# Scores of half the lags on TensorE, unfolded by VectorE, and a second normalization summed on ScalarE

## The chip, the cores and the metric

The kernel runs on one core of a Trainium2 chip. The metric is device time in microseconds (us) of one execution. TensorE (PE in the profile, PEld for its weight loads) multiplies, VectorE (DVE), ScalarE (ACT) and GpSimd (POOL) work element by element, SyncE (SP) issues the DMA transfers. All five run their own lists of instructions and meet at semaphores. Before the change the median of three runs is 552.41 us (552.38 to 552.47).

## The reference, cut to what matters

```python
# x, ctx: (8, 256, 1024); heads of 128 columns, but every column is handled by itself
q = layernorm(x); k = v = ctx
corr = ifft(fft(q, axis=L) * conj(fft(k, axis=L))).real     # 256 lags for every column
w, idx = top_k(corr over lags, 11); w = softmax(w)
attn[pos] = sum_i w[i] * v[min(idx[i] + pos, 255)]
x = x + tanh(g_xattn) * attn
h = layernorm(x)
x = x + tanh(g_ffn) * (h @ W.T + b + ((h @ A.T) * probs) @ B)
```

## The kernel before

A batch's 256 rows are held as 128 pairs: row i and row 255 - i stand beside each other in one partition, so that sums and differences of the pairs ("folds") halve every Fourier transform. A unit is half a batch: 512 columns on all 256 rows, 16 units in all. The expert matrices A and B are folded into W once, in 16 steps called `prepare_weights`, that are spread over the first 150 us.

For unit u the steps are these. ScalarE takes the row sums and squares of x (`row_sums`, `row_squares`, once for each batch), GpSimd makes scale and shift of them (`query_scales`), ScalarE normalizes (`normalize_queries`), GpSimd folds (`fold_queries`, `fold_values`). TensorE transforms queries (`query_spectra`, into `tq_ps`) and values (`even_values`, `odd_values`, into `vo_ps`); ScalarE copies the values' spectra to `V`. VectorE multiplies spectra (`score_products`, `score_sums`, into `QX`), and `scores` on TensorE (L268, L269) transforms them back to 256 lags: four tiles of 128 columns, each the sum of two fp32 matmuls that are 256 columns wide. ScalarE copies the result from `tq_ps` to `corr` (`copy_scores`, L504). VectorE finds the eleven greatest (`first_tops`, `top_differences`, `last_tops`), ScalarE exponentiates (`top_exps`, `top_logs`, `all_exps`), VectorE picks (`choose`), GpSimd folds the weights (`fold_weights`). TensorE turns them (`turn_weights`, L278), ScalarE copies them (`copy_weights`, L527), TensorE transforms them (`even_weights`, L283; `odd_weights`, L288), VectorE multiplies with the values' spectra (`even_products`, `odd_products`, `product_sums`), TensorE transforms back (`outputs`, L295) and VectorE adds to x (`add_outputs`).

The second normalization's mean and variance come from VectorE (`layer_stats`, L869, L873). Then, for each row block j of 128 rows: ScalarE normalizes (`normalize_rows`, L551), TensorE turns (`turn_rows`, L303, into `tq_ps`), ScalarE rounds (`round_rows`, L558), VectorE takes the rest (`rest_of_rows`), TensorE multiplies with W (`ffn_rounded`, L316, and `ffn_rest`, L323), VectorE adds (`add_ffn`), SyncE stores. Row block j follows unit j + 3 or so.

The order of the work on every engine is written out by hand, as calls of these steps. From unit 3 on TensorE's list is a loop over k = 3 to 10 (the profile has it from 143.8 to 371.8 us), and after it the last units are written out again. `tq_ps` holds three things by turns: query spectra, scores, turned rows. A wait on `c_evac` (ScalarE has copied the scores) frees it. The blocks of x stand in a ring of four batches, `xr`.

The end of a loop on TensorE reads, in the code:

```python
                scores(k + 2, qp_done, 2 * (k + 3))
                outputs(k, vo_evac, k + 3)
                turn_weights(k + 1, p2o_done, 2 * (k + 1))
                ffn_rest(k - 3)
```

and the next one begins with `even_weights(k)`, `turn_rows(k - 3)`, `even_values(k + 2)`, `odd_weights(k)`.

Of the kernel before, what the change touches and what calls it, by code (L numbers as in the profile page):

```python
# [21 lines left out]
RING = 4  # L22
# [6 lines left out]
QC, QS, OC, OS, IDENT = range(0, 5 * P, P)  # L29
# [3 lines left out]
SC, SS = 0, L  # L33
EC, ES, OSIN, OCOS = range(2 * L, 2 * L + 4 * P, P)
INVERSE = 2 * L + 4 * P


LN1_STEPS, LN2_STEPS = 3, 4
# [5 lines left out]
def build(nc, x, ctx_kv, v_last, g_attn, g_ffn, W, bias, A, B, probs, table, value_table, inverse, out):  # L44
    with ExitStack() as ctx:
# [17 lines left out]

        xr = sb("xr", [P, RING, 2, D])
        qh = sb("qh", [P, 2, HALF])
        scrap = sb("scrap", [P, D], BF16)
# [17 lines left out]
        top_rel, top_exp = (sb(n, [P, TILES, TOPK]) for n in ("top_rel", "top_exp"))  # L84
        top_sum, log_sum, exp_bias = (sb(n, [P, TILES]) for n in ("top_sum", "log_sum", "exp_bias"))
# [5 lines left out]
        minus_mean, row_sq = (sb(n, [P, BATCH, 2]) for n in ("minus_mean", "row_sq"))  # L91
        stats, mv = sb("stats", [P, 2, 2, 2, 6]), sb("mv", [P, BATCH, 2, 2])
        var_eps = [sb(f"var_eps{n}", [P, BATCH, 2]) for n in (1, 2)]
        rstd = [sb(f"rstd{n}", [P, BATCH, 2]) for n in (1, 2)]
        shift = [sb(f"shift{n}", [P, BATCH, 2]) for n in (1, 2)]
        minus_half = sb("minus_half", [P, 2])
        g_in, g_t = sb("g_in", [P, 2]), sb("g_t", [P, 2])
# [6 lines left out]
        pB = xr[:, 3, :, :]  # L104
# [9 lines left out]
        ld_v, ld_vl = ([sem(f"{n}{b}") for b in range(BATCH)] for n in ("ld_v", "ld_vl"))  # L114
# [10 lines left out]
        qp_done, qs_done, c_full, c_evac = (sem(n) for n in ("qp_done", "qs_done", "c_full", "c_evac"))  # L125
        top_step, rel_done, top_summed, bias_done, fold_step = (sem(n) for n in ("top_step", "rel_done", "top_summed",
# [5 lines left out]
        stats_done, mv_done, ln2_step, xhat_done = (sem(n) for n in ("stats_done", "mv_done", "ln2_step", "xhat_done"))  # L132
# [14 lines left out]
        def _(sp):  # L147
# [24 lines left out]
            first_rows(0)  # L172
# [34 lines left out]
        def _(pe):  # L207
# [52 lines left out]
            def scores(u, read, count):  # L260
# [184 lines left out]
        def _(act):  # L445
# [219 lines left out]
            for k in range(5, 10):  # L665
# [12 lines left out]
                if k % 2 == 1:  # L678
                    double_last((k + 3) // 2)
# [640 lines left out]
```

## Time and profile before

| | |
|---|---|
| median of three runs | 552.41 us |
| the profiled execution | 554.81 us, of which the span of its instructions is 553.0 us |
| PE busy | 498.4 us, 90% of the span, 1888 instructions |
| DVE busy | 415.9 us, 75%, 771 instructions |
| ACT busy | 238.2 us, 43% |
| POOL busy | 264.9 us, 48% |
| DMA | 37.71 MB, mean 68 GB/s |

The share of busy time is an average over the start (to about 144 us, with the preparation of the weights), the loop (to about 372 us) and the end. The granted TensorE clock is a share of 2.4 GHz; in the loop it is 1.00 throughout.

### The profile page before, as it was taken

Reading aid. Unit: us, or ns where it says so; the run is one execution under the profiler, and the core shown is the slowest. Engines: PE = TensorE matmul, PEld = TensorE weight load, DVE = VectorE, ACT = ScalarE, POOL = GpSimd, SP = SyncE. Lnnn points to the kernel's source line nnn. Section 1 sums busy time; section 2 is a strip of 40 time slices with the busy share of each in tenths; the row PEclk is TensorE's granted clock in tenths of the full one; section 3 lists DMA queues with packets and bytes.
Section 4 is the critical chain, followed back from the end, with each engine's and each line's share of the span. In section 5 each row is a group of like instructions: output and inputs, shape, how many; then the busy total and the mean of one; then the engine's idle time right before and its main releaser. Section 6 shows DMA issues by size and latency. Waiting matters only on the chain.

```text
span 553.0 us, 5687 instructions
## 1 busy us (share of the span) xinstructions
PE 498.4 (90%) x1888; PEld 340.4 (62%) x1888; DVE 415.9 (75%) x771; ACT 238.2 (43%) x349; POOL 264.9 (48%) x237
## 2 busy tenths in 40 slices
PE   0399896897899999999999999999999999979696
PEld 0255462455476767676777776766676767756575
DVE  0149999897989979797979797979796997736410
ACT  3528443653846255634653365535523620410200
POOL 1654927486748373737364645561483810130400
PEclk9999998897999999999999999999999999999699
DMA  7980003033000502040204020312000000000000
GB/s 255 412 329 1 1 0 114 1 114 114 0 1 0 165 27 77 0 183 8 77 0 165 27 76 1 123 68 76 1 38 38 2 19 21 38 39 0 38 39 38
DMA packets 9788, 37.71 MB, mean 68 GB/s; under 512 B 1568, under 2 KB 1568, under 8 KB 8736
## 3 DMA queue, kind: packets, MB, share of 16 engines
q1 hardware_dynamic: 9200, 37.36, 18.3%
q8 instruction: 15, 0.25, 0.2%
q14 instruction: 13, 0.11, 0.1%
q10 hardware_dynamic: 560, 0.00, 0.1%
HBM read 28.97 MB, written 8.39 MB: 68 GB/s over the span
## 4 chain that ended last, share of the span: by engine, by line
PE 79%; DVE 10%; issue 3%; ACT 3%; DMA 2%; POOL 1%; SPq 0%; DVEq 0%; ACTq 0%
PE fo_ps L316 21%; PE fo_ps L323 9%; PE tq_ps L268 5%; PE tq_ps L269 5%; PE vo_ps L295 5%; PE vo_ps L296 5%; PE tq_ps L230 4%; PE fo_ps L219 4%; PE xw_ps L288 3%; PE xw_ps L289 2%; PE xw_ps L278 2%; PE tq_ps L303 2%; DMA prob<-in_value_table 2%; DVE WX L840 2%; PE xw_ps L283 2%
## 5 line engine op out<-in xcount | busy, mean ns | idle before, releaser
L1158 POOL TENSOR_TENSOR prob<-left 128x512 f32<-128x512 f32 x32 | 40.0, 1273 | 114.8 <-DVE left L830 114.8
L316 PE MATMUL fo_ps<-w_hi,xT_r 128*128 128x512 f32 x256 | 87.8, 425 | 2.2 <-ACT xT_r L558 2.2
L316 PE MATMUL fo_ps<-w_lo_r,xT_r 128*128 128x512 f32 x256 | 81.8, 401 | 0.0
L323 PE MATMUL fo_ps<-w_hi,xT_r 128*128 128x512 f32 x256 | 64.6, 404 | 0.0
L316 PEld LDWEIGHTS fo_ps<-w_hi,xT_r 128*128 128x128 f32 x256 | 49.1, 193 | 20.5 <-issue 6.5
L316 PEld LDWEIGHTS fo_ps<-w_lo_r,xT_r 128*128 128x128 f32 x256 | 48.9, 191 | 12.0
L323 PEld LDWEIGHTS fo_ps<-w_hi,xT_r 128*128 128x128 f32 x256 | 47.4, 188 | 12.4 <-issue 1.9
L1147 POOL TENSOR_TENSOR xr<-xr,gbias 128x1024 f32<-128x1024 f32 x16 | 37.8, 2366 | 23.3 <-ACT xhat L551 23.3
L797 DVE MAX8 top<-corr 128x8 f32<-128x256 f32 x64 | 22.5, 413 | 30.9 <-ACT corr L504 30.9
L268 PE MATMUL tq_ps<-inv,QX 128*128 128x256 f32 x128 | 40.3, 398 | 6.0 <-DVE QX L789 5.4
L1118 POOL TENSOR_TENSOR KV<-vt 128x512 f32<-128x512 f32 x16 | 20.4, 1272 | 48.4 <-PE vo_ps L257 36.9
L884 DVE TENSOR_TENSOR xr<-xr,fo_ps 128x1024 f32<-128x1024 f32 x16 | 19.4, 1210 | 31.4 <-PE fo_ps L323 31.4
L504 ACT ACTIVATE corr<-tq_ps 128x1024 f32<-128x1024 f32 x16 | 16.4, 1023 | 59.5 <-PE tq_ps L269 59.5
L269 PE MATMUL tq_ps<-inv,QX 128*128 128x256 f32 x128 | 39.5, 391 | 0.0
L1128 POOL TENSOR_TENSOR KV_r<-KV,KV_r 128x1024 fp32r<-128x1024 f32 x16 | 38.0, 2375 | 2.1 <-ACT KV_r L484 2.1
L520 ACT ACTIVATE prob<-corr,exp_bias 128x256 f32<-128x256 f32 x64 | 27.2, 496 | 25.2 <-DVE exp_bias L824 25.2
L558 ACT ACTIVATE xT_r<-tq_ps 128x1024 fp32r<-128x1024 f32 x16 | 16.4, 1026 | 44.6 <-PE tq_ps L303 44.6
L839 DVE TENSOR_TENSOR WX<-xw_ps,V 128x1024 f32<-128x1024 f32 x16 | 19.5, 1217 | 19.6 <-issue 16.7
L268 PEld LDWEIGHTS tq_ps<-inv,QX 128*128 128x128 f32 x128 | 25.0, 198 | 14.0 <-DVE QX L789 8.2
L295 PE MATMUL vo_ps<-WX,inv 128*128 128x512 f32 x64 | 32.8, 593 | 0.8 <-ACT V L498 0.8
L296 PE MATMUL vo_ps<-WX,inv 128*128 128x512 f32 x64 | 32.7, 592 | 0.0
L527 ACT ACTIVATE WX<-xw_ps,g_t 128x1024 f32<-128x1024 f32 x16 | 17.8, 1115 | 34.4 <-PE xw_ps L278 31.9
(110 smaller groups left out, 1136.7 us busy)
## 6 DMA issues: line engine op xcount, KB each, us to landing
xr<-in_x SPq DMA_DIRECT2D x16, 512.0 KB, 3.9
vt<-in_ctx SPq DMA_DIRECT2D x8, 1024.0 KB, 7.1
out<-xr SPq DMA_DIRECT2D x16, 512.0 KB, 2.6
vl<-in_v_last SPq DMA_DIRECT2D x8, 512.0 KB, 4.6
w_lo<-in_W SPq DMA_DIRECT2D x8, 512.0 KB, 16.1
xr<-in_B SPq DMA_DIRECT2D x1, 1024.0 KB, 12.8
xhat<-in_A SPq DMA_DIRECT2D x1, 512.0 KB, 13.1
gbias<-in_A SPq DMA_DIRECT2D x1, 512.0 KB, 14.2
```

The lines of the kernel that those rows point to most:

```text
L219: last = mm(fo_ps[:, q, :], A_sb[a][:, kd * P:(kd + 1) * P], pB[:, a, q * HALF:(q + 1) * HALF], start=(a == 0), stop=(a == 1))
L268: mm(ps, QX[:, 0, cols], inv[:, SC:SC + L], start=True, stop=False)
L269: last = mm(ps, QX[:, 2, cols], inv[:, SS:SS + L], start=False, stop=True)
L295: mm(vo_ps[:, n, :], inv[:, c0:c0 + P], WX[:, p0, :], start=True, stop=False)
L296: last = mm(vo_ps[:, n, :], inv[:, c1:c1 + P], WX[:, p1, :], start=False, stop=True)
L316: mm(fo_ps[:, q, :], xT_hi[:, k, :], wt[:, k, q * HALF:(q + 1) * HALF], start=(k == 0 and wt is w_hi), stop=False)
L323: last = mm(fo_ps[:, q, :], xT_lo[:, k, :], w_hi[:, k, q * HALF:(q + 1) * HALF], start=False, stop=(k == KD - 1))
L520: nc.scalar.activation(prob[:, t, :], corr[:, t, :], ACT.Exp, bias=exp_bias[:, t:t + 1]).then_inc(exp_done, 1)
L797: nc.vector.max(top[:, t, 0:8], corr[:, t, :]).then_inc(top_step, 1)
L1128: ptt(KV_r[:, 0::2, :], KV[:, 0::2, :], KV_r[:, 1::2, :].bitcast(F32), ALU.subtract).then_inc(kv_lo, 1)
L1147: ptt(x_tile(j // 2, j % 2), x_tile(j // 2, j % 2), gbias[:, :], ALU.add).then_inc(gb_added, 1)
L1158: ptt(prob[:, :, f * P:(f + 1) * P], left[:, :, 0:P], left[:, :, P:L], op).then_inc(fold_step, 1)
```

## The change

**Scores.** The query pairs are taken about another row: row i stands beside row (253 - i) mod 256, with row 254 in the last place. With that centre the lags mirror each other, so that a cosine part and a sine part over 128 lags give all 256: their sum is one half, their difference the other. `scores` now runs eight fp32 matmuls that are 128 columns wide, the cosine part into the first half of `tq_ps` and the sine part into the second, without adding them up in `tq_ps`. ScalarE copies the first half alone to `corr`. A new step on VectorE, `unfold_scores`, subtracts and adds the second half, straight from `tq_ps`. `tq_ps` is free only after it: `turn_rows` and the first `query_spectra` wait on `corr_done` in place of `c_evac`.

**Own copy of x.** As the folds of queries and outputs no longer share their pairs, a second input `xq` holds x in the queries' pairing, 1 MB for each batch, loaded to one buffer (`load_queries`). The ring of x falls from four batches to three, and x itself is needed from `add_outputs` on. `even_weights` keeps the old table under a new name (`WC`, `WS`).

**Second normalization.** `layer_stats` goes from VectorE. ScalarE has `output_sums` and `output_squares` in its place, two passes over 128x1024 for each of a batch's two row blocks. GpSimd's scaling has three small steps in place of four.

**Order.** The lists of all engines are written anew. In the loop's end on TensorE:

```diff
-                turn_rows(k - 3, c_evac, k + 2)
                 even_values(k + 2, x1_step, 3 * k)
+                query_spectra(k + 2, ft_lo, k - 2)
                 odd_weights(k, p2e_done, 2 * (k + 1))
...
+                ffn_rest(k - 3)
                 outputs(k, vo_evac, k + 3)
                 turn_weights(k + 1, p2o_done, 2 * (k + 1))
-                ffn_rest(k - 3)
+                turn_rows(k - 2, corr_done, 2 * (k + 3))
```

The core of the rest:

```diff
@@ TensorE
-                for t in range(TILES):
-                    cols = slice(t * P, (t + 1) * P)
-                    ps = tq_ps[:, t // 2, t % 2 * L:(t % 2 + 1) * L]
-                    mm(ps, QX[:, 0, cols], inv[:, SC:SC + L], start=True, stop=False)
-                    last = mm(ps, QX[:, 2, cols], inv[:, SS:SS + L], start=False, stop=True)
+                for n, (c, plane) in enumerate(((SC, 0), (SS, 2))):
+                    for t in range(TILES):
+                        cols = slice(t * P, (t + 1) * P)
+                        last = mm(tq_ps[:, n, cols], QX[:, plane, cols], inv[:, c:c + P], start=True, stop=True)
@@ ScalarE
+            def output_sums(b):
+                act.wait_ge(x1_step, 2 * X1_STEPS * (b + 1))
+                for r in range(2):
...
+                    nc.scalar.activation(scrap[1][:, :], x_tile(b, r), ACT.Identity, scale=-1.0 / D,
+                                         accum_out=shift[1][:, b, r:r + 1]).then_inc(sum2_done, 1)
+
+            def output_squares(b):
+                act.wait_ge(sum2_done, 2 * (b + 1))
+                for r in range(2):
...
+                    nc.scalar.activation(scrap[1][:, :], x_tile(b, r), ACT.Square, bias=shift[1][:, b, r:r + 1],
+                                         accum_out=rstd[1][:, b, r:r + 1]).then_inc(sq2_done, 1)
...
-                nc.scalar.activation(corr[:, :, :].rearrange("p (n t) l -> p n (t l)", n=2), tq_ps[:, :, :],
-                                     ACT.Copy).then_inc(c_evac, 1)
+                nc.scalar.activation(corr[:, :, 0:P], tq_ps[:, 0, :].rearrange("p (t l) -> p t l", t=TILES), ACT.Copy
+                                     ).then_inc(c_evac, 1)
@@ VectorE
+            def unfold_scores(u):
+                odd = tq_ps[:, 1, :].rearrange("p (t l) -> p t l", t=TILES)
+                dve.wait_ge(c_evac, u + 1)
+                tt(corr[:, :, P:L], corr[:, :, 0:P], odd, ALU.subtract).then_inc(corr_done, 1)
+                dve.wait_ge(corr_done, 2 * u + 1)
+                tt(corr[:, :, 0:P], corr[:, :, 0:P], odd, ALU.add).then_inc(corr_done, 1)
...
-            def layer_stats(u):
-                b, h = u // 2, u % 2
-                dve.wait_ge(x1_step, X1_STEPS * (u + 1))
-                for r in range(2):
-                    nc.vector.bn_stats(stats[:, b % 2, r, h, :], x_half(u)[:, r, :]).then_inc(stats_done, 1)
-                if h == 1:
-                    dve.wait_ge(stats_done, 2 * (u + 1))
-                    for r in range(2):
-                        nc.vector.bn_aggr(mv[:, b, r, :], stats[:, b % 2, r, :, :]).then_inc(mv_done, 1)
@@ SyncE
+            def load_queries(b):
+                if b > 0:
+                    sp.wait_ge(qhat_done, 4 * b)
+                sp.dma_start(xq_sb[:, :, :], xq[b]).then_inc(ld_xq[b], 16)
...
             for k in range(0, 8):
                 store(k)
                 if k % 2 == 0:
+                    load_queries((k + 8) // 2)
                     load_values((k + 8) // 2)
```

TensorE's list around the end of one loop, from the last score matmul before (L278 is `turn_weights`, L323 `ffn_rest`, L303 `turn_rows`):

```order
L269 MATMUL tq_ps<-inv,QX 128x256
L295 MATMUL vo_ps<-WX,inv 128x512
L296 MATMUL vo_ps<-WX,inv 128x512
L295 MATMUL vo_ps<-WX,inv 128x512
L296 MATMUL vo_ps<-WX,inv 128x512
L278 MATMUL xw_ps<-tab,prob 128x128 x8
L323 MATMUL fo_ps<-w_hi,xT_r 128x512 x16
L283 MATMUL xw_ps<-WX,tab 128x512
L284 MATMUL xw_ps<-WX,tab 128x512
L303 MATMUL tq_ps<-tab,xhat 128x128 x8
```

The same place now, from `ffn_rest` (L332) on; L304 and L305 are `outputs`, L287 is `turn_weights`, L312 `turn_rows`, L292 `even_weights`:

```order
L332 MATMUL fo_ps<-w_hi,xT_r 128x512 x16
L304 MATMUL vo_ps<-WX,inv 128x512
L305 MATMUL vo_ps<-WX,inv 128x512
L304 MATMUL vo_ps<-WX,inv 128x512
L305 MATMUL vo_ps<-WX,inv 128x512
L287 MATMUL xw_ps<-tab,prob 128x128 x8
L312 MATMUL tq_ps<-tab,xhat 128x128 x8
L292 MATMUL xw_ps<-WX,tab 128x512
L293 MATMUL xw_ps<-WX,tab 128x512
```

Between `turn_weights` and `even_weights`, which needs ScalarE's copy of what was turned, there stood sixteen matmuls of `ffn_rest`; now there stand the eight of `turn_rows`.

VectorE's list in the loop before, from `choose` (L830) on; L797 to L805 are `first_tops`, L860 to L863 `add_outputs`, L809 and L811 `top_differences`, L839 `even_products`:

```order
L830 SCALAR_TENSOR_TENSOR left<-left,prob 128x1024
L797 MAX top<-corr 128x8 x4
L802 MATCH_REPLACE left<-top,corr 128x256 x4
L805 MAX top<-left 128x8 x4
L860 TENSOR_TENSOR xr<-xr,vo_ps 128x2x512
L862 TENSOR_TENSOR xr<-xr,vo_ps 128x512
L863 TENSOR_TENSOR xr<-xr,vo_ps 128x512
L809 TENSOR_TENSOR top_rel<-top 128x44
L811 MEMSET top 128x4x5
L839 TENSOR_TENSOR WX<-xw_ps,V 128x1024
L840 TENSOR_TENSOR WX<-xw_ps,V 128x1024
L884 TENSOR_TENSOR xr<-xr,fo_ps 128x1024
```

The same place now, from `choose` (L849) on; L806 and L808 are `unfold_scores`, L828 and L830 `top_differences`, L896 `add_ffn`, L882 to L885 `add_outputs`:

```order
L849 SCALAR_TENSOR_TENSOR left<-left,prob 128x1024
L806 TENSOR_TENSOR corr<-corr,tq_ps 128x4x128
L808 TENSOR_TENSOR corr<-corr,tq_ps 128x4x128
L816 MAX top<-corr 128x8 x4
L821 MATCH_REPLACE left<-top,corr 128x256 x4
L824 MAX top<-left 128x8 x4
L828 TENSOR_TENSOR top_rel<-top 128x44
L830 MEMSET top 128x4x5
L896 TENSOR_TENSOR xr<-xr,fo_ps 128x1024
L882 TENSOR_TENSOR xr<-xr,vo_ps 128x2x512
L884 TENSOR_TENSOR xr<-xr,vo_ps 128x512
L885 TENSOR_TENSOR xr<-xr,vo_ps 128x512
```

The two instructions of `unfold_scores` stand ahead of `first_tops`, and `top_differences` comes directly behind it, ahead of `add_ffn` and `add_outputs`.

TensorE's list at the end, from the last `turn_weights` (L278) on, before (L288 and L289 are the last `odd_weights`; the last `outputs` comes behind 32 matmuls of `ffn_rounded(13)`, of which the first four stand here):

```order
L278 MATMUL xw_ps<-tab,prob 128x128 x8
L303 MATMUL tq_ps<-tab,xhat 128x128 x8
L283 MATMUL xw_ps<-WX,tab 128x512
L284 MATMUL xw_ps<-WX,tab 128x512
L288 MATMUL xw_ps<-WX,tab 128x512
L289 MATMUL xw_ps<-WX,tab 128x512
L316 MATMUL fo_ps<-w_hi,xT_r 128x512 x2
L316 MATMUL fo_ps<-w_lo_r,xT_r 128x512 x2
```

The same place now, from the last `turn_weights` (L287) on; L297 and L298 are the last `odd_weights`, L304 and L305 the last `outputs`, L325 `ffn_rounded(13)`:

```order
L287 MATMUL xw_ps<-tab,prob 128x128 x8
L292 MATMUL xw_ps<-WX,tab 128x512
L293 MATMUL xw_ps<-WX,tab 128x512
L297 MATMUL xw_ps<-WX,tab 128x512
L298 MATMUL xw_ps<-WX,tab 128x512
L304 MATMUL vo_ps<-WX,inv 128x512
L305 MATMUL vo_ps<-WX,inv 128x512
L304 MATMUL vo_ps<-WX,inv 128x512
L305 MATMUL vo_ps<-WX,inv 128x512
L325 MATMUL fo_ps<-w_hi,xT_r 128x512 x2
L325 MATMUL fo_ps<-w_lo_r,xT_r 128x512 x2
```

The last `outputs` now stands directly behind the last `odd_weights`, and both `ffn_rounded(13)` and `ffn_rest(13)` behind it.

## Rows read from the trace of the kernel before

**Rows 1.** Busy time by stretch: one loop, and the sum over all eight loops.
```profile
202.16:230.45 28.29, 28.29 (x116) 20.08 (x115) 24.23 (x48) 16.74 (x25) 15.11 (x13) 1.00 0.10 38
...
sum 227.99, PE 226.91 PEld 160.60 DVE 198.68 ACT 113.31 POOL 127.45; mean PE 28.36 PEld 20.07 DVE 24.83 ACT 14.16 POOL 15.93
```

**Rows 2.** PE's waits in the loops, 143.8 to 371.8: total, times, longest.
```profile
PE xw_ps L283 <- ACT WX L527: 1.2, 1, 1.2
PE xw_ps L288 <- DVE WX L840: 1.0, 1, 1.0
```

**Rows 3.** The chain in one loop: start us, length us, what.
```profile
239.77 7.46 PE fo_ps L316 x32
247.24 0.43 PE tq_ps L268 x2
...
255.00 3.73 PE fo_ps L323 x16
...
260.45 0.87 PE tq_ps L303 x8
```

**Rows 4.** Timeline, the first score matmul's two weight loads after a pause.
```profile
36.28 0.30 PEld L268 LDWEIGHTS tq_ps<-inv,QX 128*128 128x128 f32 x2 [1.34 <-issue]
```

**Rows 5.** Groups of instructions by line: the weight loads of the score matmuls.
```profile
L268 PEld LDWEIGHTS tq_ps<-inv,QX 128*128 128x128 f32 x128 | 25.0, 198 | 14.0 <-DVE QX L789 8.2
```

**Rows 6.** Groups by line on DVE, 202.16 to 371.78.
```profile
L869 DVE BATCH_NORM_STATS2 stats<-xr 128x6 f32<-128x512 f32 x12 | 7.7, 680 | 0.0
...
L847 DVE TENSOR_TENSOR WX<-xw_ps,V 128x1024 f32<-128x1024 f32 x6 | 7.3, 1212 | 0.0
...
L862 DVE TENSOR_TENSOR xr<-xr,vo_ps 128x512 f32<-128x512 f32 x6 | 4.1, 687 | 0.2
```

**Rows 7.** Groups by line on ACT, 202.16 to 371.78.
```profile
L466 ACT ACTIVATE scrap<-xr,minus_mean 128x1024 bf16<-128x1024 f32 x6 | 6.9, 1144 | 0.1
...
L458 ACT ACTIVATE scrap<-xr 128x1024 bf16<-128x1024 f32 x6 | 6.3, 1049 | 6.5 <-DMA xr<-in_x 6.5
...
L504 ACT ACTIVATE corr<-tq_ps 128x1024 f32<-128x1024 f32 x6 | 6.1, 1023 | 16.7 <-PE tq_ps L269 16.7
...
L466 ACT ACTIVATION_READ_ACCUMULATOR scrap<-xr,minus_mean 128x1 f32 x6 | 1.1, 190 | 0.0
```

**Rows 8.** The chain from 140 to 146, where nothing covers ScalarE's copy.
```profile
141.71 0.89 PE xw_ps L278 x8
...
142.62 1.12 ACT WX L527
...
143.79 1.12 PE xw_ps L283 x2
```

**Rows 9.** Timeline around 88 us, GpSimd and one VectorE instruction.
```profile
86.93 2.49 POOL L1152 TENSOR_TENSOR w_lo_r<-w_lo,w_hi 128x512 fp32r<-128x512 f32 x2
...
88.16 4.84 DVE L809 TENSOR_TENSOR top_rel<-top 128x44 f32<-128x44 f32 x1
...
89.39 2.33 POOL L1128 TENSOR_TENSOR KV_r<-KV,KV_r 128x1024 fp32r<-128x1024 f32 x1
91.68 1.25 POOL L1152 TENSOR_TENSOR w_lo_r<-w_lo,w_hi 128x512 fp32r<-128x512 f32 x1
```

**Rows 10.** Busy time in a stretch of the start.
```profile
40.00:80.00 40.00, 37.41 (x117) 20.77 (x116) 37.15 (x80) 25.01 (x41) 21.10 (x19) 1.00 0.03 11
```

**Rows 11.** PE's waits from 370 us to the end.
```profile
PE tq_ps L303 <- ACT xhat L551: 3.4, 1, 3.4
PE xw_ps L288 <- DVE WX L840: 2.7, 2, 2.5
```

**Rows 12.** The chain behind the last second normalization.
```profile
517.95 1.98 PE tq_ps L303 x8
...
521.03 10.33 PE fo_ps L316 x32
```

**Rows 13.** DMA issues: size of one, median us to landing.
```profile
vt<-in_ctx SPq DMA_DIRECT2D x8, 1024.0 KB, 7.1
```

More of the change, by code:

```diff
@@ L966, in _ @@
             choose(4)
+            unfold_scores(5)
             first_tops(5)
+            add_ffn(0)
+            top_differences(5)
             add_outputs(3)
-            top_differences(5)
+            top_sums(5)
+            rest_of_rows(1)
             even_products(4)
-            rest_of_rows(1)
             last_tops(5)
-            top_sums(5)
-            add_ffn(0)
-            layer_stats(3)
+            exp_biases(5)
             score_products(6)
-            exp_biases(5)
             score_sums(6)
@@ L981, in _ @@
             choose(5)
+            unfold_scores(6)
             first_tops(6)
+            add_ffn(1)
+            top_differences(6)
             add_outputs(4)
-            top_differences(6)
+            top_sums(6)
+            rest_of_rows(2)
             even_products(5)
-            add_ffn(1)
-            rest_of_rows(2)
             last_tops(6)
-            top_sums(6)
-            layer_stats(4)
+            exp_biases(6)
             score_products(7)
-            exp_biases(6)
             score_sums(7)
@@ L1027, in _ @@
                 choose(k)
-            first_tops(13)
-            add_outputs(11)
-            even_products(12)
-            add_ffn(8)
-            rest_of_rows(9)
-            layer_stats(11)
+                unfold_scores(k + 1)
+            first_tops(12)
+            top_differences(12)
+            add_ffn(7)
+            add_outputs(10)
+            top_sums(12)
+            rest_of_rows(8)
+            even_products(11)
+            last_tops(12)
+            score_products(13)
+            exp_biases(12)
+            score_sums(13)
+            odd_products(11)
+            product_sums(11)
+            choose(12)
+            unfold_scores(13)
+            first_tops(13)
             top_differences(13)
             top_sums(13)
+            add_ffn(8)
+            add_outputs(11)
+            rest_of_rows(9)
+            even_products(12)
+            exp_biases(13)
             last_tops(13)
-            exp_biases(13)
+            choose(13)
             odd_products(12)
@@ L1041, in _ @@
             score_sums(14)
-            choose(13)
+            unfold_scores(14)
+            add_ffn(9)
             add_outputs(12)
-            add_ffn(9)
             first_tops(14)
+            even_products(13)
             top_differences(14)
+            rest_of_rows(10)
+            last_tops(14)
             top_sums(14)
-            rest_of_rows(10)
-            even_products(13)
             exp_biases(14)
-            layer_stats(12)
-            last_tops(14)
-            choose(14)
             score_products(15)
@@ L1056, in _ @@
             odd_products(13)
+            unfold_scores(15)
             product_sums(13)
             add_ffn(10)
+            rest_of_rows(11)
+            choose(14)
+            add_outputs(13)
             first_tops(15)
-            rest_of_rows(11)
-            add_outputs(13)
-            layer_stats(13)
+            top_differences(15)
+            add_ffn(11)
+            top_sums(15)
+            rest_of_rows(12)
             even_products(14)
-            top_differences(15)
             last_tops(15)
-            top_sums(15)
-            add_ffn(11)
-            rest_of_rows(12)
             exp_biases(15)
+            add_ffn(12)
             odd_products(14)
@@ L1072, in _ @@
             choose(15)
[L1073 removed]
+            add_outputs(14)
             even_products(15)
[L1075 removed]
+            rest_of_rows(13)
             odd_products(15)
             product_sums(15)
[L1078 to L1079 removed]
             add_outputs(15)
[L1081 removed]
             add_ffn(13)
```

589 lines of the change are left out of this document (280 added, 309 removed).

## The prediction

> **What bounds the kernel now.** I read three views in this order: busy time by stretch, TensorE's waits, and the chain that ended last. In the eight loops TensorE is busy 226.91 of 227.99 us at full granted clock, VectorE 24.23 of 28.29 us in one loop, ScalarE and GpSimd about half of it [rows 1]. TensorE's waits in all eight loops come to 2.2 us, all in the first two [rows 2]: these two take 58.3 us (227.99 less six of 28.28), 1.8 more than their share. So each loop is TensorE's list, one matmul behind the other, and the chain in a loop holds nothing else [rows 3]. What shortens that list shortens the loop, until VectorE, 4 us behind, or a new wait takes over. The start is another matter: from 40 to 80 us VectorE is busy 37.15 of 40 [rows 10]. At the end TensorE waits 3.4 us for the last normalized rows and 2.7 for products [rows 11], and works at half clock behind the first of these pauses: eight turns take 1.98 us where they take 0.87 in a loop, 32 matmuls 10.33 instead of 7.46 [rows 12, 3].
>
> **Scores.** One score matmul, 256 columns, takes 0.43 us in two passes of 0.215 [rows 3]; eight make 3.44. Now the columns are half as many, again with two weight loads for each matmul: sixteen passes. No row shows an fp32 pass of 128 columns, so I bound it. Below: the eight turns of `turn_rows`, each with a weight load of its own and 128 columns, take 0.87, 0.109 each [rows 3], which is also half of 0.215; 16 x 0.109 = 1.74. Above: a weight load is recorded as 0.198 [rows 5]; if passes could not follow faster, 16 x 0.198 = 3.17. Against the upper end speaks the first pair of loads after a pause, two in 0.30 [rows 4]: if one lasts 0.198, the second began 0.10 behind the first, so loads overlap. I take 1.74, 1.70 less in a loop.
>
> Here a rule speaks against the change. The Trainium skill, "TensorE: Matmul & The Clock Gate", Part 2, Back-to-back issue gap, says that in a stream of loads and matmuls the spacing is set by both, and gives about 81 ns at 128 columns where streaming alone would be about 56. By that ratio, an estimate from the page, a pass would take 0.158 and the scores 2.5 us. The turns at 0.109 do not bear it out, but they are no fp32 products.
>
> **The copy behind turn_weights.** `even_weights` needs ScalarE's copy of the turned weights. Uncovered it costs 143.79 - 141.71 - 0.89 = 1.19 us [rows 8]. Before, `ffn_rest` (3.73 [rows 3]) hid it; now `turn_rows` hides 0.87, and 0.32 stays open. The loop on TensorE: 28.29 - 1.70 + 0.32 = 26.91.
>
> **Does VectorE keep up?** `layer_stats` goes (2 x 0.68), `unfold_scores` comes, two instructions over 128x512 with one source in `tq_ps`, for which I take 0.69 from `add_outputs`, an instruction of that kind [rows 6]. The sum stays at 24.2 of 26.9, so 2.7 us are left for waits. Let `even_weights` begin at 0. With 0.86 for an fp32 matmul of 512 columns and 0.233 for one in `ffn_rounded` [rows 3], the scores end at 16.3; ScalarE's copy, now half of 1.02 and a little [rows 7], at 16.9; the unfolding at 18.3. `first_tops` and `top_differences` last to about 23.0, `add_ffn` to 24.2. `outputs` ends at 24.9, so VectorE waits 0.7 and adds until 27.4; `rest_of_rows` waits for ScalarE's rounding, until 29.2; `even_products` ends at 31.6, 4.7 into the next loop, where `odd_weights` needs it at 5.3. Products, sums and `choose` (each about 1.2 for 1024 elements [rows 6]) end at 15.6, 1.3 before the next copy. All waits fit, the least margin is 0.6. `turn_rows` needs the unfolding at 25.7, 7 us after it is done, so the longer hold on `tq_ps` costs nothing.
>
> ScalarE gets two passes with their accumulator reads for each row block, 1.05 + 1.14 + 2 x 0.19 = 2.57 us [rows 7], one block for each loop, and loses 0.45 at the copy: 14.2 busy becomes 16.3 of 26.9. The sums stand behind `round_rows`, the squares behind `all_exps`, both ahead of a pause for TensorE; nothing, then. The own copy of x loads in about 7 us like `vt`, also 1 MB [rows 13]; its buffer is free at 20.3 of a loop and `row_sums` reads it at about 28. Behind it on SP only `load_values` waits, for a fold that ends later. In the ring of three a batch's load has over a loop. I put these at nothing; if the copy came late by 2 us, ScalarE's slack would take it.
>
> Eight loops: 8 x 26.91 = 215.3, and the 1.8 of the first two kept: 217.1 against 227.99, 10.9 less.
>
> **Start.** VectorE gets five unfoldings (5 x 1.38 = 6.9) and loses the statistics of two units (2.7): 4.2 more. Against it the score wait ahead of `first_tops` shrinks by 1.70 + 0.45; I count it in three of five units, -6.4. Net -2.2, bounds -6.6 (all five) and +4.2 (none).
>
> **End.** Scores of three units: -5.1. The last normalization needs 2.6 for `add_outputs`, 2.5 for sums, 2.7 for squares, about 1.5 on GpSimd (no row; small steps) and 1.2 to normalize, 10.5; but now 7.46 + 3.73 = 11.2 of matmuls stand in front, so the wait of 3.4 and its half clock go: 3.4 + 1.1 + 2.9 = 7.4 less. In exchange the last `outputs` waits for four VectorE instructions of 1.2, 4.8, and I charge it the same 4.0 for the clock, since the pause is as long. The last copy is open: 1.2. VectorE's order has `add_ffn` ahead of products that TensorE waits for; I put 2 on that. Sum -0.5; bounds -8 (clock kept, no waits) and +6.
>
> **Sum.** The profiled execution took 554.8: span 553.0 and 1.8 around it. 554.8 - 10.9 - 2.2 - 0.5 = 541.2. The median is 2.4 below the profiled execution, so 538.8: I say 539.
>
> **The rivals.**
> - *Loads and matmuls get in each other's way.* Halfway between 0.109 and 0.198, a pass takes 0.154, the scores 2.46: 0.72 more in eleven units (loops and end), 547. The skill's ratio above falls here. For it: no fp32 row so narrow. Against it: [rows 4] and the turns. At the full 0.198 it is 1.43 more, 555, slower than before.
> - *VectorE sets the loop.* Its idle time before is 28.29 - 24.23 = 4.06. If the chain through copy, tops, products and scores keeps all of that, the loop stays near 28.3 and only start and end are left: 550. For it: copy and unfolding now stand in series ahead of `first_tops`. Against it: TensorE reaches the scores at the same place, and they end sooner.
> - *Slower: VectorE is shut out by GpSimd.* `top_differences` (0.2 us) once took 4.84, to the very end of four GpSimd instructions in a row [rows 9]. It now stands at 22.8 of the loop, where I have GpSimd finishing `fold_values` at 22.5. ScalarE's list has `top_exps` ahead of `copy_weights`, so a late `top_differences` holds the copy that `even_weights` waits for. The slack is 2.5 us; from a wait of 3.9 on the loop is longer than before. At 4.84 it is 2.3 more, 29.2: 539 + 18 = 557. For it: the margin of 0.3. Against it: a gap follows `fold_values`, since `rest_of_values` needs ScalarE first. The Trainium skill, "SBUF — State Buffer", SBUF: two separate sides, says that the pair of ports is held for one whole instruction; by that the wait would end after one, at most 2.3 here, and nothing would be lost. The row shows a wait through three, so the row's price stands.
>
> **How the numbers follow.** The forecast 0.62 (its own range 531 to 546, from 0.3 in the loop and half of the other bounds); loads halfway 0.10, in full 0.06; VectorE 0.10; shut out 0.09; still faster than 531 0.03. About 0.2% can be told from no change here. Faster: 0.62 + 0.03 and most of the 0.20 at 547 to 550, 0.80; slower: most of the 0.15 at 555 and 557, 0.14; same 0.06. The range 529 to 552 leaves out the two slow cases and a little below.
>
> **What would show it.** Right: loops of 26.7 to 27.2 us; sixteen score passes in 1.75; a pause of 0.3 ahead of `even_weights` in each loop and no other; no pause ahead of the last `turn_rows` but one ahead of the last `outputs`. Wrong: passes spaced 0.15 or more; PE waiting for VectorE's `even_products` in each loop (the second rival); `top_differences` of more than 3 us in each loop (the third).

## The result and the profile after

The median is 563.70 us (563.39 to 565.72, four executions) against 552.39 beside it: a ratio of 1.0213, 95% interval 1.0189 to 1.0237. The kernel is slower by 2.1%, where 539 and faster was forecast. The profiled execution took 565.72, with a span of 563.9; the other three took 563.39 to 563.86.

Busy time by stretch of the changed kernel, in the columns of [rows 1]: the start until `even_weights(3)`, the eight loops, the end; then two loops apart.

```profile
0.00:152.90 152.90, 100.34 (x322) 57.60 (x322) 111.83 (x210) 77.16 (x122) 84.22 (x79) 0.91 0.37 140
152.90:373.65 220.75, 213.46 (x912) 152.24 (x912) 201.11 (x366) 130.56 (x202) 129.21 (x110) 0.99 0.24 83
373.65:563.90 190.25, 163.58 (x654) 115.23 (x654) 112.43 (x180) 61.71 (x91) 51.49 (x41) 0.94 0.09 34
...
208.58:235.41 26.83, 26.50 (x114) 18.95 (x114) 24.80 (x48) 16.43 (x26) 14.33 (x13) 1.00 0.23 88
...
342.72:373.65 30.93, 26.51 (x114) 18.95 (x114) 28.88 (x45) 17.68 (x29) 18.99 (x16) 1.00 0.31 102
```

In the kernel before, the same marks stood at 143.79 [rows 8] and 371.62, with the span's end at 553.0. So the start is 9.1 longer, the loops are 7.1 shorter, the end is 8.9 longer; together 10.9, the whole difference of the spans. One loop is 26.83 (five of them are), where 26.91 was forecast; the first two take 2.0 more together, where 1.8 was kept for them; the last is 30.93, with the same TensorE work.

The chain in a loop, to hold against [rows 3]: start us, length us, what.

```profile
215.84 7.28 PE fo_ps L325 x32
223.12 1.78 PE tq_ps L278 x16
...
226.28 3.63 PE fo_ps L332 x16
...
233.34 0.89 PE xw_ps L287 x8
234.25 1.12 ACT WX L554
235.41 1.12 PE xw_ps L292 x2
```

The sixteen score passes take 1.78, 0.111 each. The weight loads' group, of 208.58 to 342.72, beside [rows 5]:

```profile
L278 PEld LDWEIGHTS tq_ps<-inv,QX 128*128 128x128 f32 x80 | 9.7, 191 | 0.4
```

A load is recorded as 191 ns, yet one starts every 0.111 us: loads overlap here.

What lengthens the start is in TensorE's waits from 79 to 153 us (total, times, longest):

```profile
PE xw_ps L297 <- DVE WX L859: 12.7, 2, 9.8
PE tq_ps L278 <- DVE QX L801: 6.0, 2, 3.8
PE tq_ps L312 <- ACT xhat L578: 5.8, 1, 5.8
```

Behind the 9.8 stands the row that answers to [rows 9]: VectorE's subtraction of 44 elements, and GpSimd beside it (timeline).

```profile
110.04 8.35 DVE L828 TENSOR_TENSOR top_rel<-top 128x44 f32<-128x44 f32 x1
...
109.89 2.48 POOL L1157 TENSOR_TENSOR w_lo_r<-w_lo,w_hi 128x512 fp32r<-128x512 f32 x2
112.34 2.33 POOL L1146 TENSOR_TENSOR KV_r<-KV,KV_r 128x1024 fp32r<-128x1024 f32 x1
114.64 1.25 POOL L1127 TENSOR_TENSOR eq<-qh 128x512 f32<-128x512 f32 x1
115.86 1.25 POOL L1128 TENSOR_TENSOR oq<-qh 128x512 f32<-128x512 f32 x1
117.08 1.25 POOL L1157 TENSOR_TENSOR w_lo_r<-w_lo,w_hi 128x512 fp32r<-128x512 f32 x1
```

Eleven of the sixteen subtractions take 0.19 to 0.21; this one ends at 118.39, with the last of six GpSimd instructions that follow each other without a gap (118.33). Not every meeting is so long. In the same trace, at 81 us, the subtraction waits only for the instruction that GpSimd is at, although the next one follows without a gap (the subtractions at 58.41 and 205.21, of 1.17 and 2.04, end in the same way):

```profile
81.00 1.28 POOL L1136 TENSOR_TENSOR KV<-vt 128x512 f32<-128x512 f32 x1
81.25 1.09 DVE L828 TENSOR_TENSOR top_rel<-top 128x44 f32<-128x44 f32 x1
82.22 1.29 POOL L1137 TENSOR_TENSOR KV<-vt 128x512 f32<-128x512 f32 x1
```

Behind the 5.8 stands the bias. The chain from the last preparation on:

```profile
139.00 1.73 PE fo_ps L226 x4
141.59 6.82 DMA gbias<-in_b
...
149.55 1.22 ACT xhat L578
...
151.85 1.01 ACT WX L554
152.90 2.07 PE xw_ps L292 x2
```

SP issues the bias only once the last preparation matmul is done, since it lands in a buffer that held A. In the new order that is at 140.7; before, the bias was issued at 119.13. ScalarE, in order, stands at `scale_bias` until it has landed.

In the last loop the row of the start comes again; e4 below shows that this is why that loop is 4.1 longer:

```profile
365.75 6.57 DVE L828 TENSOR_TENSOR top_rel<-top 128x44 f32<-128x44 f32 x1
```

At the end, the chain behind scores(13) holds a detour through GpSimd:

```profile
392.28 1.14 ACT scrap L475 x2
...
395.05 0.70 POOL rstd L1113
...
396.02 2.47 POOL prob L1163 x2
398.58 1.68 DVE left L821 x5
```

GpSimd's list has the last query scales ahead of `fold_weights(12)`, and they wait for squares that ScalarE takes behind the copy of scores(13); so VectorE's `first_tops(13)` waits for `fold_weights(12)`. And TensorE's waits from 373 us to the end begin with

```profile
PE vo_ps L304 <- DVE WX L874: 7.8, 2, 5.0
PE xw_ps L292 <- ACT WX L554: 5.6, 2, 4.4
PE tq_ps L312 <- ACT xhat L578: 3.8, 1, 3.8
PE xw_ps L297 <- DVE WX L859: 2.5, 1, 2.5
PE tq_ps L278 <- DVE QX L801: 2.4, 2, 2.1
...
PE vo_ps L265 <- DVE xr L885: 1.9, 1, 1.9
```

The 5.0 is ahead of outputs(15), the other 2.8 ahead of outputs(14). The 3.8 is the end of the detour: `turn_rows(9)` waits for its normalized rows. The 3.4 that TensorE waited ahead of `turn_rows(14)` before [rows 11] is gone.

### The profile page after: what moved, and what is told of

Its sections match the earlier page's. It is cut to its first block, busy times and chain, and to the rows that moved or that the text cites. A ratio compares the mean times of both kernels' runs of the same rounds, so it can differ in the third digit from the quotient of the medians.

```text
span 563.9 us, 5742 instructions
## 1 busy us (share of the span) xinstructions
PE 477.4 (85%) x1888; PEld 325.1 (58%) x1888; DVE 425.4 (75%) x755; ACT 269.4 (48%) x413; POOL 264.9 (47%) x229
## 4 chain that ended last, share of the span: by engine, by line
PE 69%; DVE 12%; ACT 6%; DMA 5%; issue 4%; POOL 3%; SPq 1%; DVEq 0%; ACTq 0%; POOLq 0%
PE fo_ps L325 19%; PE fo_ps L332 8%; PE tq_ps L278 5%; PE vo_ps L304 4%; PE vo_ps L305 4%; PE tq_ps L237 4%; PE xw_ps L292 3%; PE fo_ps L226 3%; DMA gbias<-in_A 3%; PE xw_ps L297 3%; ACT WX L554 3%; PE xw_ps L293 3%; PE xw_ps L298 2%; PE xw_ps L287 2%; DVE top_rel L828 2%
## 5 line engine op out<-in xcount | busy, mean ns | idle before, releaser
L325 PE MATMUL fo_ps<-w_hi,xT_r 128*128 128x512 f32 x256 | 84.8, 413 | 2.2 <-ACT xT_r L585 2.2
L325 PE MATMUL fo_ps<-w_lo_r,xT_r 128*128 128x512 f32 x256 | 79.0, 390 | 0.0
L332 PE MATMUL fo_ps<-w_hi,xT_r 128*128 128x512 f32 x256 | 61.0, 390 | 0.0
L325 PEld LDWEIGHTS fo_ps<-w_hi,xT_r 128*128 128x128 f32 x256 | 48.0, 188 | 18.5 <-issue 6.6
L1110 POOL TENSOR_SCALAR rstd<-rstd 128x2 f32<-128x2 f32 x16 | 3.9, 244 | 108.0 <-ACT scrap L493 58.1
L325 PEld LDWEIGHTS fo_ps<-w_lo_r,xT_r 128*128 128x128 f32 x256 | 48.1, 188 | 10.2
L332 PEld LDWEIGHTS fo_ps<-w_hi,xT_r 128*128 128x128 f32 x256 | 47.8, 188 | 9.8
L896 DVE TENSOR_TENSOR xr<-xr,fo_ps 128x1024 f32<-128x1024 f32 x16 | 19.3, 1207 | 39.5 <-PE fo_ps L332 39.5
L278 PE MATMUL tq_ps<-inv,QX 128*128 128x128 f32 x256 | 35.2, 296 | 11.4 <-DVE QX L801 11.4
L278 PEld LDWEIGHTS tq_ps<-inv,QX 128*128 128x128 f32 x256 | 33.7, 209 | 16.7 <-DVE QX L801 15.4
L531 ACT ACTIVATE corr<-tq_ps 128x512 f32<-128x512 f32 x16 | 9.6, 597 | 69.7 <-PE tq_ps L278 69.7
L304 PE MATMUL vo_ps<-WX,inv 128*128 128x512 f32 x64 | 35.8, 643 | 8.0 <-DVE WX L874 8.0
L305 PE MATMUL vo_ps<-WX,inv 128*128 128x512 f32 x64 | 34.8, 626 | 0.0
L226 PE MATMUL fo_ps<-xr,xhat 128*128 128x512 f32 x32 | 17.4, 627 | 19.7 <-DMA gbias<-in_A 19.7
L297 PE MATMUL xw_ps<-WX,tab 128*128 128x512 f32 x32 | 18.6, 664 | 15.2 <-DVE WX L859 15.2
L882 DVE TENSOR_TENSOR xr<-xr,vo_ps 128x1024 f32<-128x1024 f32 x16 | 19.5, 1217 | 15.0 <-PE vo_ps L305 15.0
```

Of the source, the lines that this page charges most:

```text
L226: last = mm(fo_ps[:, q, :], A_sb[a][:, kd * P:(kd + 1) * P], pB[:, a, q * HALF:(q + 1) * HALF], start=(a == 0), stop=(a == 1))
L278: last = mm(tq_ps[:, n, cols], QX[:, plane, cols], inv[:, c:c + P], start=True, stop=True)
L297: mm(xw_ps[:, 0, :], tab[:, OC:OC + P], wfold[:, 1, :], start=True, stop=True)
L304: mm(vo_ps[:, n, :], inv[:, c0:c0 + P], WX[:, p0, :], start=True, stop=False)
L305: last = mm(vo_ps[:, n, :], inv[:, c1:c1 + P], WX[:, p1, :], start=False, stop=True)
L325: mm(fo_ps[:, q, :], xT_hi[:, k, :], wt[:, k, q * HALF:(q + 1) * HALF], start=(k == 0 and wt is w_hi), stop=False)
```

## The experiments

All are the changed kernel with small edits. "ew" is the start of `even_weights` of a unit in the profiled execution: ew3 ends the start, ew11 the loops. Medians are of all executions; the kernel before stayed at 552.0 to 552.5 beside them.

| kernel | ew3 | ew11 | ew12 | span | median us |
|---|---|---|---|---|---|
| before | 143.79 | 371.62 | 399.10 | 553.0 | 552.39 |
| changed | 152.90 | 373.65 | 405.15 | 563.9 | 563.70 |
| e1, subtraction with one tensor | 158.89 | 385.94 | 417.20 | 575.8 | 577.60 |
| e2, bias, first place | 152.03 | 372.25 | 404.84 | 565.0 | 564.72 |
| e4, two moves at the loops' end | 146.16 | 362.23 | 387.99 | 546.2 | 553.47 |
| e5, e1 + e2 + e4 | 156.30 | 380.35 | 406.55 | 565.1 | 566.69 |
| e6, subtraction on ScalarE | 143.20 | 360.41 | 391.55 | 549.8 | 553.47 |
| e7, e4 + bias, second place | 147.88 | 364.10 | 389.88 | 548.4 | 549.57 |
| e8, e7 + e6 | 138.84 | 355.23 | 382.03 | 540.8 | 543.00 |
| e9, e8 + two moves in the end | 140.29 | 355.36 | 382.16 | 540.1 | 542.31 |
| e10, e9 + sums first | 140.44 | 355.52 | 382.32 | 537.9 | 540.88 |
| e11, the end's order as before | 138.79 | 355.17 | 381.97 | 541.6 | 543.63 |
| e12, e8 + one exchange | 138.70 | 355.11 | 381.91 | 541.8 | 545.73 |
| e13, e10 + copy of x first | 142.80 | 357.78 | 384.57 | 540.1 | 541.64 |

**e1: the subtraction with one tensor.**

```
-tt(top_rel[:, :, :], top[:, :, 0:TOPK], top[:, :, 0:1].broadcast_to(...), ALU.subtract)
+for t in range(TILES):
+    last = nc.vector.tensor_scalar(top_rel[:, t, :], top[:, t, 0:TOPK], top[:, t, 0:1], None, ALU.subtract)
```

> The changed kernel, with top_differences as four tensor_scalar subtractions of 11 elements (one tensor each, the maximum as a scalar) in place of one tensor_tensor with two SBUF inputs; semaphores and order stay. Theory A, VectorE is shut out by GpSimd whenever an operation with two SBUF inputs meets a run of GpSimd instructions: the 8.35 us at 110 and the 6.57 us at 365.8 fall to about 0.5, even_weights(3) begins about 8 us earlier (145 instead of 152.9), the loop that took 30.93 takes about 27.5; 563.7 becomes about 552, at most 12 less. Rival B, the start is set by the bias load on SP and the shut-out is hidden under it: even_weights(3) moves by less than 2 and only the late loop gains, 560. Rival C, the wait is one for a semaphore or for the first maxima and not for GpSimd: both rows stay at 6 to 8 us and the time stays within 1 of 563.7.

577.60: slower by 14, which no theory had. One of its 64 instructions, in the last loop (timeline):

```profile
377.66 6.55 DVE L829 TENSOR_SCALAR top_rel<-top 128x11 f32<-128x11 f32 x1
```

Eleven elements from one tensor stand as long as 44 from two. The group of these lines took 38.8 us where the changed kernel's took 21.4: four instructions meet GpSimd oftener than one. The form with one tensor isn't free of GpSimd, so this kernel could not separate theory A from rival C. The Trainium skill, "SBUF — State Buffer", Who interferes with whom, has tensor_scalar among the operations that can take the pair of ports which VectorE shares with GpSimd; this row agrees.

**e2: the bias earlier.** The last preparation moved on TensorE, and the bias put ahead of two loads of x.

```
             turn_weights(2, p2o_done, 4)
+            prepare_weights(15)
             even_weights(2, wf_done, 3)
...
-            prepare_weights(15)
             outputs(2, vo_evac, 5)
```

> The changed kernel, with the last preparation matmul (prepare_weights(15)) moved on TensorE from behind odd_values(4) to between turn_weights(2) and even_weights(2), and the bias load ahead of the two loads of x that wait for it on SP. Theory A: the bias is issued near 112 instead of 141.6, scale_bias waits for nothing, ScalarE's 7.0 us wait and TensorE's 5.8 ahead of turn_rows(0) go, even_weights(3) begins 5 to 7 us earlier; 557 to 559. Rival B: the shut-out of VectorE is what makes the start late and the bias is hidden beside it: less than 2 us, 562 to 564.

564.72, and ew3 0.9 earlier. The bias was issued at 123.07 instead of 141.59, but the new place made a wait of its own:

```profile
PE fo_ps L226 <- DVE w_lo L786: 10.7, 1, 10.7
```

This matmul needs VectorE's `prepare_weights(13)`, which stands behind `top_differences(3)`, in the shut-out of 8.3. Now it held back `even_weights(2)` too. By its result this is nearest to rival B (562 to 564), but because of the place; e7 tries another.

**e4: two moves at the loops' end.**

```
-            fold_queries(13)
             rest_of_values(13)
+            fold_queries(13)
             gated_bias(8)
...
+            row_squares(7)
             copy_scores(13)
-            row_squares(7)
```

> The changed kernel, with two small moves at the loops' end: GpSimd takes rest_of_values(13) ahead of fold_queries(13), so that it has to wait for ScalarE as in the loops, and ScalarE takes row_squares(7) ahead of copy_scores(13). Theory A: GpSimd's gap lets top_differences(12) through, the loop of 30.93 takes 27 to 28 (3 to 4 less), and the step after it 31.5 loses 2 to 2.5 since the last query scales no longer hold back GpSimd's fold_weights(12); 557 to 560 if the end keeps both. Rival B: from there on VectorE's list is the bound and takes back what is won, 562 to 564. Rival C: the gap doesn't let VectorE in (what it waits for isn't GpSimd): the row of 6.57 stays, 561 to 563.

553.47, 10.2 less. The timeline of GpSimd and of VectorE's subtraction in the last loop:

```profile
357.26 0.60 POOL L1142 COPY KV<-vl 1x512 f32<-1x512 f32 x1
359.03 2.38 POOL L1146 TENSOR_TENSOR KV_r<-KV,KV_r 128x1024 fp32r<-128x1024 f32 x1 [1.17 <-ACT KV_r L511]
361.36 1.28 POOL L1127 TENSOR_TENSOR eq<-qh 128x512 f32<-128x512 f32 x1
...
358.41 0.20 DVE L828 TENSOR_TENSOR top_rel<-top 128x44 f32<-128x44 f32 x1
```

`rest_of_values` first has to wait 1.17 for ScalarE, and in that gap the subtraction takes 0.20. With the same semaphores on VectorE, only GpSimd's order differs up to here: the 6.57 was GpSimd's. The traces of the other runs agree: with the old order it is 6.58 (e2), with the new one 0.20 again (e7). That loop takes 26.82, 4.1 less, and the step behind it 25.76 where it took 31.50: 5.7 less, not 2 to 2.5. The expectation had left out the clock: behind the wait of 3.8 ahead of `turn_rows(9)` TensorE works for 4.6 us at a granted clock of 0.50, and in e4 that wait is 0.4 and the clock 1.00. That the squares' move won this step is read from the chain, as e4 makes both moves at once; e6 and e8 below bear it out (31.14 without the moves and 26.80 with them, both without the subtraction). Of the profiled execution one caution: it took 548.0, the nine others, which have no trace, 553.0 to 554.5. In it no subtraction took more than 2.04, and ew3 came at 146.16, though nothing ahead of it was changed. At 113.6 us GpSimd happened to pause for 0.34, behind the first of the instructions that shut the subtraction out for 8.35 in the changed kernel; there it took 0.79.

**e5: these together.**

> All edits of the three kernels before in one. Theory A, the three losses lie one behind the other on the chain that ends last: the gains add up, 8 for the start by the subtraction, 5 by the bias, 6 for the last loop and the step after it (where the subtraction and the gap win the same 4): 563.7 becomes 543 to 547, faster than the kernel before (552.4). Rival B, they cover each other or the end takes them back: 552 to 558.

566.69, neither of both: with e1's four subtractions and e2's place in it, nothing of what e4 won is left. It told nothing that its parts do not.

**e6: the subtraction on ScalarE.** ScalarE negates the maxima and takes the exponentials with that as bias and their sums; VectorE's `top_differences` keeps only its memset, and `top_sums` goes.

```
+nc.scalar.activation(exp_bias[:, :], top[:, :, 0], ACT.Copy, scale=-1.0)
+for t in range(TILES):
+    nc.scalar.activation(top_rel[:, t, :], top[:, t, 0:TOPK], ACT.Exp, bias=exp_bias[:, t:t + 1],
+                         accum_out=top_sum[:, t:t + 1])
```

> The changed kernel, with top_differences taken off VectorE: ScalarE negates the maxima, takes the exponentials with that bias and their sums (five instructions with four accumulator reads, about 2 us, where it had one of 0.22), VectorE loses the subtraction and top_sums. Theory A, the shut-out of VectorE at the subtraction is what costs: even_weights(3) begins at 145 to 147 instead of 152.9 (as in the execution of the two moves that the shut-out spared: 146.2), the loop that took 30.93 takes 26.8 to 27.5, loops between stay at 26.8; 552 to 555. Rival B, another operation of VectorE with two SBUF inputs (score_sums, choose, product_sums) meets the same run of GpSimd instructions and takes the loss over: 558 to 564. Rival C, ScalarE's 1.8 us more in each unit hold back copy_weights: loops of 27.5 to 28.5 and 560 to 570.

553.47, as theory A has it, but ew3 came at 143.20, 9.7 earlier instead of 6 to 8, and the loops take 217.2. GpSimd has the same run of instructions at 108 to 118, and VectorE now works through it: `even_products(2)` ends at 112.5 instead of 121.3. Neither rival shows. With e4 this shows what the subtraction waited for: GpSimd's instructions. It does not show why some meetings end with one of them and others with the last.

**e7 and e8: the bias again, and all three.** The last preparation now stands behind `odd_weights(2)`, where VectorE has already done what it waits for.

> The two moves at the loops' end (553.5), and prepare_weights(15) on TensorE directly behind odd_weights(2), where what it waits for has been done, with the bias load ahead of x. Theory A: scale_bias no longer waits 7 us; even_weights(3) begins 5 to 6 earlier, 547 to 549. Rival B: the shut-out at 110 us delays odd_weights(2) as much as everything else, and the next wait (the first rows' normalization, the products) takes the bias's place: 551 to 554.

> The two moves, the early bias and the subtraction on ScalarE together. Theory A, three losses on one chain: 541 to 545, even_weights(3) at 139 to 142, eight loops in 215 to 217. Rival B, they cover each other in the start: 546 to 550. Rival C, ScalarE's longer list takes it back: above 550.

e7: 549.57, 3.9 less than e4, though its profiled execution had the shut-out in the start (8.37); ew3 is 5.0 earlier than in the changed kernel, theory A, and the time lies half a microsecond above its range. e8: 543.00 (ratio 0.983, 0.9795 to 0.9865), theory A. In e8 the three stretches read

```profile
0.00:138.84 138.84, 96.98 (x322) 54.80 (x322) 102.02 (x201) 82.87 (x162) 85.74 (x80) 0.96 0.40 149
138.84:355.23 216.39, 213.73 (x912) 152.46 (x912) 192.56 (x352) 140.30 (x266) 124.28 (x108) 0.99 0.25 84
355.23:540.80 185.57, 161.28 (x654) 113.91 (x654) 109.36 (x171) 65.19 (x115) 57.37 (x44) 0.96 0.10 39
```

Against the kernel before that is 5.0 less in the start, 11.4 less in the loops, 4.2 more in the end.

**e9, e10, e11: the end's order.** e9 puts `ffn_rest(10)` ahead of scores(15), and `ffn_rest(12)` behind odd_weights(14) (VectorE's `add_ffn(12)` behind product_sums(14)). e10 adds `product_sums(13)` ahead of `unfold_scores(15)` on VectorE. e11 keeps e9's first move and e10's, and gives TensorE the former order in units 14 and 15.

```
-            scores(15, qp_done, 32)
             ffn_rest(10)
+            scores(15, qp_done, 32)
...
-            ffn_rest(12)
             odd_weights(14, p2e_done, 30)
+            ffn_rest(12)
```

> As the last, and two moves in the end: ffn_rest(10) ahead of scores(15), ffn_rest(12) behind odd_weights(14) with add_ffn(12) behind product_sums(14) on VectorE. Theory A, the new order of the end leaves TensorE waiting where a matmul list stood before: the wait of 3.8 us ahead of scores(15) and 3.6 of the 5.0 ahead of outputs(14) are covered, with some half clock behind them: 6 to 9 less than the kernel without them. Rival B, the end is VectorE's list and what TensorE saves comes back at the next wait: 0 to 2 less.

> The kernel with all edits so far (542.3), and on VectorE product_sums(13) ahead of unfold_scores(15). Theory A: the first move in the end failed only because VectorE, in order, now unfolds scores that come 3 us later before it makes the sums that outputs(13) waits for; with the sums first, TensorE's wait ahead of outputs(13) (about 3 us with its half clock) goes, even_weights(14) comes 3 earlier (453.6 instead of 456.6) and the time is 539 to 540. Rival B: the next scores, tops and weights of unit 15 are then late by the same and even_weights(15) stays at 480: 542.

> As the last, but TensorE's order in units 14 and 15 again as in the kernel before: ffn_rest(11) between even_weights(14) and odd_weights(14), ffn_rounded(12) between odd_weights(14) and outputs(14), ffn_rest(12) behind these outputs, turn_rows(12) and turn_rows(13) behind the turned weights (their copy's cover); VectorE takes even_products(14) ahead of add_ffn(11), and add_ffn(12) behind add_outputs(14). Theory A, in the end what counts is a block of matmuls between each pair of products: no pause ahead of outputs(14) (5.0 us in the changed kernel) and none ahead of even_weights(14) and (15) for the copy; 535 to 538. Rival B, VectorE's list is the bound in the end: 541 to 544.

e9: 542.31, 0.7 less, rival B. The expectation had two waits at the wrong place: ahead of outputs(14) it was 2.8, the 5.0 belongs to outputs(15); ahead of scores(15) it was 2.1, the 3.8 belongs to `turn_rows(9)`. Both waits that the moves aim at got smaller (ahead of outputs(14) only 1.2 is left, for a copy), but from 400 to 460 us there are new ones:

```profile
PE tq_ps L312 <- DVE corr L814: 2.2, 1, 2.2
...
PE vo_ps L304 <- DVE WX L874: 1.1, 1, 1.1
```

The scores came later, so VectorE's unfolding came later, and behind it the sums for outputs(13). e10: 540.88 (ratio 0.9784, 0.9744 to 0.9824), 1.4 less. The second of these waits is gone, the first has grown to 2.9: half of theory A. e11: 543.63, rival B by its time, but by other waits. With `turn_rows(12)` earlier TensorE waits 2.0 for its normalized rows (the other 1.4 of the row below stands ahead of `turn_rows(9)`, as in e10), and one half of `product_sums(14)` took 3.42 instead of 1.2 (TensorE's waits in the whole span, and the timeline):

```profile
PE tq_ps L312 <- ACT xhat L584: 3.4, 2, 2.0
...
468.91 3.42 DVE L874 TENSOR_TENSOR WX<-WX 128x1024 f32<-128x1024 f32 x1
468.33 2.92 POOL L1140 TENSOR_TENSOR xr<-xr,gbias 128x1024 f32<-128x1024 f32 x1 [12.83 <-ACT xhat L584]
```

It has two SBUF inputs as well, and stood until GpSimd's `gated_bias` was done at 471.25. So the shut-out is not `top_differences`' alone.

**e12: the exchange in the end.** `ffn_rounded(13)` ahead of outputs(15), as in the kernel before.

> The two moves, the early bias and the subtraction on ScalarE (543.0), with ffn_rounded(13) ahead of outputs(15) again, where the kernel before had it. It measures the exchange in the end. By the prediction's own prices (3.4 and 4.0 for the wait and the half clock behind it that come back ahead of turn_rows(14), 4.8 and 4.0 for those that go ahead of outputs(15)): 1.4 less, 541.6. By the trace: outputs(15) wins 5.0 and 3.2 of half clock, but ends 2.3 later than its products would allow, the normalization behind it takes 10.3 with only ffn_rest(13) (3.65) beside it, a wait of 6.7 and 4.0 for the clock: 2 to 3 more, 545 to 546.

545.73, by medians 2.7 more than e8. Its waits, 466 to 512 us:

```profile
PE tq_ps L312 <- ACT xhat L584: 6.5, 1, 6.5
PE vo_ps L304 <- DVE WX L874: 2.8, 1, 2.8
```

The 5.0 ahead of outputs(15) is gone and 6.5 came ahead of turn_rows(14); the 32 matmuls behind it take 9.28. The four executions spread over 543.7 to 548.0 and overlap with e8's (542.4 to 545.5). So the gain of 1.4 is not there, as expected from the trace; how much is lost, if anything, stays open. In the traced executions the end is 1.1 longer (186.7 against 185.6).

**e13: the copy of x first.** SP issues the second copy of x and its values ahead of the x rows.

> The fastest so far (540.9: all edits, with the sums first), and on SP the second batch's copy of x and values issued ahead of the first two batches' x rows, which until now lie ahead of them in the queue. Theory A, the copy's late landing (38.4, 7.8 us after its issue) is a loss of the start: it lands near 34.5, ScalarE's wait of 2.7 ahead of row_sums(1) goes, even_weights(0) begins 2 to 3 earlier than 57.3 and the time is 538 to 539. Rival B, as the prediction has it, ScalarE's slack takes a copy that comes 2 us late, and the start hangs on GpSimd's folds and VectorE: even_weights(0) moves by less than 0.7, 540 to 542. Rival C, the x rows now come later than add_outputs(0) wants them: slower.

541.64, no gain, rival B. ScalarE's `row_sums(1)` no longer waits (2.7 in e10), but ew0 came at 58.5 against 57.3; this execution was 1.1 late already when it issued the copy (31.7 against 30.6), so ew0 stayed where it was.

## Why the prediction was wrong

*Loops: right where no shut-out fell.* 26.83 against 26.91, scores 1.78 against 1.74, and ahead of `even_weights` a pause of 0.3 in each (TensorE's waits from 208 to 343 us are 2.5 in six; the first is 0.9, behind the subtraction of 2.04); VectorE (24.8 busy) and ScalarE keep up, so the rival in which VectorE sets the loop is out, and that of loads and matmuls too. By the estimate from the Trainium skill's 81 to 56 ns ("TensorE: Matmul & The Clock Gate", Part 2, Back-to-back issue gap) the scores would have taken 2.5 us; these fp32 passes do not show it. In e8 all eight loops take 216.4, forecast 217.1.

*The step that failed first: the slow rival was placed in the loop alone.* The prediction had the mechanism, with its row [rows 9], and dismissed it by a gap that follows `fold_values`. That holds in the five steady loops: there the subtraction starts 23.0 us into the loop, where 22.8 was put, and takes 0.204 on average. It does not hold where GpSimd's list is another: in the start, with weight preparations between, and in the last loop, where `fold_queries(13)` stands ahead of `rest_of_values(13)`. At both places the new order on VectorE brings the subtraction into such a run. Price: 9.7 in ew3 by e6 (in the time 6.6, between e7 and e8), 4.1 of the loop by e4. The row's 4.84 was also taken as its length; at these two places the wait lasted to the end of GpSimd's run, 8.35 and 6.57. Three other meetings in the same trace ended with one GpSimd instruction (1.17, 1.09, 2.04), and what decides between the two is not shown.

*The start, -2.2, measured +9.1.* Besides the shut-out the bias was left out: the prediction counted the copies of x on SP, not the bias that waits there for the last preparation, which the change moves behind odd_values(4). Price: 5.0 in ew3 by e7, 3.9 in the time. With both gone the start is 5.0 less, inside the bounds of -6.6 to +4.2. How much of it the unfoldings and the shorter score waits make was not measured apart.

*The end, -0.5, measured +8.9.* At outputs(15) the costs were sized well: 5.0 of wait where 4.8 was put, 3.2 for the half clock behind it (6.6 for the four pairs of matmuls in e8, 3.4 at full granted clock in e12) where 4.0 was put, and no wait ahead of turn_rows(14). What this saves was sized too small: the prediction put the new normalization at 10.5, but credited only the old wait of 3.4, while 6.5 stand there in e12. Missed was GpSimd's detour through the query scales, 5.7 by e4. The "2" for VectorE's order was too small as well: from 373 us on TensorE waits 14.6 for VectorE, where it was 3.6 before, and without the 5.0 that is 6.0 more. Outputs(14) alone waits 2.8 and works at half clock behind it: in e8 the four pairs behind that pause take 1.13, 1.70, 1.71 and 0.86, the middle two at a granted clock of 0.51 and 0.50, where a pair takes 0.86 at full granted clock (2.4 GHz). After e8 the end is still 4.2 longer than before; e9 to e12 show that single moves largely shift such a wait to another place, and win 2.1 at best (e9 and e10 together). So part of the end's loss stays without a remedy that was shown. The second normalization is longer, as forecast (10.5): from the end of the last outputs to the normalized rows 7.1 before, 10.1 in e12.

*What was put at nothing.* In the start the second copy of x did land late, and bringing it forward won nothing (e13), as the prediction said.

From 563.7 the fixes lead to 543.0 (e4 10.2, bias 3.9, subtraction 6.6), 4 above the forecast 539. That it comes so near is in part luck: the start is 2.8 better than forecast, the end 4.7 worse, and e8 has less work on VectorE than the kernel that was forecast. e10 reaches 540.9, 2.2% faster than the kernel before (1.8 to 2.6).

## What to carry to other kernels

When a change moves an instruction with two SBUF inputs on VectorE, lay it against GpSimd's list at every place where that list differs, the start and the end above all, not only in the steady loop. Where a DMA waits for "all of a kind done", ask what now comes last of that kind, and what stands in order behind its receiver. A steady loop that gains as forecast can be lost twice over outside it; price start and end by their own chains, not by sums of busy time.

## What the runs showed of the hardware

- A VectorE instruction of 0.2 us waited through up to six GpSimd instructions that followed each other without a gap (8.35), and went in a gap of 1.17 at once. The Trainium skill, "SBUF — State Buffer", SBUF: two separate sides, has the lock held for one whole instruction; three meetings in the changed kernel's trace agree (1.17, 1.09, 2.04, each to the end of one instruction), but in the two of 8.35 and 6.57 VectorE waited through all that followed. No run shows what decides.
- tensor_scalar with one tensor of 11 elements is shut out as long (6.55), and `product_sums` with two inputs in SBUF waited too (3.42 instead of 1.2 in e11); the maxima and replacements, products with one source in PSUM and ScalarE's work went on beside the same runs.
- The same lists of instructions, unchanged up to there, gave a wait of 8.35 in one execution (the changed kernel) and of 0.79 in another (e4), where GpSimd paused for 0.34 behind its first instruction.
